# Softmax row maxima kept as two rows of the stacked queries, and masked attention on 192 of 256 columns

**Profile.** One profiled execution on the slowest core, in us unless ns is written; L12 is line 12 of the kernel. 1 busy time (PEld: TensorE's weight loads), 2 busy tenths in 40 slices (PEclk: granted clock), 3 DMA queues, 4 the chain that ended last, 5 costly groups with the idle time before them and its releaser, 6 DMA issues.

```text
span 5087.3 us, 65631 instructions
## 1 busy us (share of the span) xinstructions
PE 4352.3 (86%) x23112; PEld 3217.4 (63%) x23168; DVE 2520.8 (50%) x5668; ACT 1600.9 (31%) x2811; POOL 643.3 (13%) x534
## 2 busy tenths in 40 slices
PE   6788778887799999989999996777776999999995
PEld 4554555455466666666666664555555888888885
DVE  4444544445345455444555453444445555555556
ACT  2332323332333343333344331222222333333331
POOL 0000000000000000000000000000001333333332
PEclk8888888898889999999999996666666999999998
DMA  1000000000112221122221121100103000000000
GB/s 67 9 21 12 21 21 8 21 12 9 77 73 98 90 101 72 72 89 84 88 101 72 72 73 34 45 30 25 46 26 92 13 12 12 10 12 12 12 9 34
DMA packets 98406, 227.27 MB, mean 45 GB/s; under 512 B 15402, under 2 KB 61354, under 8 KB 90162
## 3 DMA queue, kind: packets, MB, share of 16 engines
q1 hardware_dynamic: 98354, 226.57, 12.7%
HBM read 196.63 MB, written 29.92 MB: 45 GB/s over the span
## 4 chain that ended last, share of the span: by engine, by line
issue 68%; PE 22%; POOL 3%; DMA 3%; DVE 1%; SPq 1%; POOLq 0%; ACT 0%; DVEq 0%; ACTq 0%
PE PS L1700 15%; PE PS L1711 8%; DMA x<-scratch_x 3%; POOL rstd L391 1%; POOL xb L1124 1%; POOL hvar L1615 1%; POOL xb L1116 0%; POOL xb L861 0%; SPq L897 0%; SPq L496 0%; DVE rr L1099 0%; DVE rr L1102 0%; DVE xn L384 0%; DVE xn L1069 0%; DVE xn L1070 0%
## 5 line engine op out<-in xcount | busy, mean ns | idle before, releaser
L331 DVE TENSOR_REDUCE neg_max<-PS 128x2 f32<-128x512 f32 x768 | 522.6, 691 | 357.1 <-PE PS L180 349.0
L295 ACT ACTIVATE prob<-PS 128x512 f32<-128x512 f32 x768 | 459.3, 598 | 602.2 <-PE PS L203 602.0
L391 POOL TENSOR_TENSOR rstd<-var_eps,minus_half 128x2 f32<-128x2 f32 (+1 forms) x136 | 103.8, 763 | 2984.3 <-DVE var_eps L380 2984.3
L1782 DVE SCALAR_TENSOR_TENSOR acc<-PS,route,acc 128x256 f32<-128x256 f32 x1088 | 451.3, 477 | 52.3 <-PE PS L1711 47.4
L1700 PE MATMUL PS<-x_high,w_high 128*128 128x512 f32 x1088 | 427.6, 393 | 27.7 <-DVEq L1801 27.7
L1823 POOL TENSOR_TENSOR h_low<-hidden_t,h_high 128x512 fp32r<-128x512 f32 x272 | 352.6, 1296 | 736.3 <-ACT h_high L1748 736.3
L1700 PE MATMUL PS<-x_low,w_high 128*128 128x512 f32 x1088 | 427.3, 393 | 0.0
L1700 PE MATMUL PS<-x_high,w_low 128*128 128x512 f32 x1088 | 423.9, 390 | 0.0
L196 PE MATMUL PS<-maxT,pick_head 128*128 128x512 f32 x768 | 421.1, 548 | 2.6
L1773 DVE TENSOR_TENSOR hidden_t<-silu_g,PS 128x512 f32<-128x512 f32 x272 | 187.3, 689 | 434.7 <-ACT silu_g L1746 434.7
L203 PE MATMUL PS<-stacked_q,stacked_k 64*128 64x256 f32 x1536 | 400.2, 342 | 0.0
(11 more groups left out here) (315 smaller groups left out, 7903.1 us busy)
## 6 DMA issues: line engine op xcount, KB each, us to landing
w_down<-in_f_down SPq DMA_DIRECT2D x32, 1408.0 KB, 9.6
w_up<-in_f_up SPq DMA_DIRECT2D x32, 1028.0 KB, 6.7
w_qkv<-in_f_qkv SPq DMA_DIRECT2D x32, 898.0 KB, 5.9
w_out<-in_f_out SPq DMA_DIRECT2D x32, 640.0 KB, 4.8
w_expert<-in_experts SPq DMA_DIRECT2D x34, 384.0 KB, 3.0
cT<-in_ctxT SPq DMA_DIRECT2D x16, 512.0 KB, 4.9
scratch_x<-y SPq DMA_DIRECT2D x16, 512.0 KB, 2.9
xT<-in_xT SPq DMA_DIRECT2D x8, 512.0 KB, 4.1
```

The lines of the kernel that those rows point to most:

```text
L295: act.activation(prob[:, n % PROBS, :, :].rearrange("p k q -> p (k q)"), PS[:, 2 + n % 2, :], ACT.Exp)\
L331: dve.tensor_reduce(neg_max[:, :, h], PS[:, h % 2, :].rearrange("p (q k) -> p q k", q=2), AX.X, ALU.max, negate=True).then_inc(a["max"].se ...
L1782: last = dve.scalar_tensor_tensor(out=acc[:, tile, :], in0=PS[:, 4 + 2 * (n % 2) + t // 2, (t % 2) * DIM:(t % 2 + 1) * DIM], scalar=route4 ...
```

**Old kernel.**

- time, median of 3: 5086.26 us
- profiled execution: time, span: 5089.15 us, 5087.3 us
- mean granted TensorE clock: 0.888
- TensorE, VectorE, ScalarE, GpSimd busy: 86%, 50%, 31%, 13%
- value matmuls of four units (L216), together: 1.07 us
- one attention of phase 2: first maximum, first exponential, exponential 20, last exponential start: 1903.55, 1914.51, 1938.30, 1955.14 us
- one attention of phase 1: first, 20th and last exponential start: 609.14, 636.25, 656.18 us

**Computes.**

```python
scores = einsum(q, k) * scale            # per head, 256 x 256
scores = where(|k - q| <= 64, scores, -inf)     # phase 1 only
out = softmax(scores) @ v
```

**Patch.** The row maxima are no longer added by a matmul of their own. Rows 48 and 49 of each 64-row stack of keys are set to 1 (a bias on the copy out of PSUM), and rows 48 and 49 of the stack of queries receive the high and the low part of the negated maxima, by two transfers for every eight units. The first product reads only 48 rows. The pick_head matmul and its matrix go, and LAG becomes 15. In phase 1 the two products, the masks, the maximum and the exponential cover only the 192 columns that the window can reach from each half of 128 rows; the probabilities are cleared once and the other 64 columns stay zero.

```diff
-LAG = 13
+LAG = 15
+STACK = 3 * HD
+        def reach(masked):
+            return (SEQ - WINDOW, WINDOW) if masked else (SEQ, 0)
         def scores(n, qt):
-                last = pe.matmul(PS[:, h % 2, qt * SEQ:(qt + 1) * SEQ],
-                                 stacked_q[r:r + 64, g, s * SEQ + qt * P:s * SEQ + (qt + 1) * P],
-                                 stacked_k[r:r + 64, g, s * SEQ:(s + 1) * SEQ], start=(mask is None),
+                last = pe.matmul(PS[:, h % 2, qt * span:(qt + 1) * span],
+                                 stacked_q[r:r + STACK, g, s * SEQ + qt * P:s * SEQ + (qt + 1) * P],
+                                 stacked_k[r:r + STACK, g, s * SEQ + qt * step:s * SEQ + qt * step + span], start=(mask is None),
         def open_scores_t(n):
                 if n % BATCH_UNITS == 0:
-                    pe.wait_ge(*a["maxT"](it, n // BATCH_UNITS + 1))
+                    pe.wait_ge(*a["maxrow"](it, 32 * (n // BATCH_UNITS + 1)))
                 if mask is not None:
-                    pe.matmul(PS[:, bank, :], identity16[:, :], mask[:, :, :], start=True, stop=False)
-                pe.matmul(PS[:, bank, :].rearrange("p (k q) -> p k q", k=2), pick_head[:, n % BATCH_UNITS, :],
-                          maxT[:, slot, :].unsqueeze(1).to_broadcast([P, 2, SEQ]), start=(mask is None), stop=False)
+                    pe.matmul(PS[:, bank, 0:2 * span], identity16[:, :], mask[:, :, :], start=True, stop=False)
         def scores_t(n, kt):
-                last = pe.matmul(PS[:, 2 + h % 2, kt * SEQ:(kt + 1) * SEQ],
+                last = pe.matmul(PS[:, 2 + h % 2, kt * span:(kt + 1) * span],
                                  stacked_k[r:r + 64, g, s * SEQ + kt * P:s * SEQ + (kt + 1) * P],
-                                 stacked_q[r:r + 64, g, s * SEQ:(s + 1) * SEQ], start=False, stop=(kt == 1))
+                                 stacked_q[r:r + 64, g, s * SEQ + kt * step:s * SEQ + kt * step + span], start=(mask is None),
+                                 stop=(mask is None or kt == 1))
         # stack of keys: the copy out of PSUM
+                    act.activation(dst[:, n // 2, :], PS[:, stack_bank(n), :], ACT.Identity, bias=ones_rows[:, :])
         # exponential and maximum on 2 * span columns
+                kept = prob[:, n % PROBS, 0:2 * (SEQ + step)].rearrange("p (k q) -> p k q", k=2)[:, :, 0:span]
+                act.activation(kept, PS[:, 2 + n % 2, 0:2 * span].rearrange("p (k q) -> p k q", k=2), ACT.Exp)
+                dve.tensor_reduce(neg_max[:, :, h], PS[:, h % 2, 0:2 * span].rearrange("p (q k) -> p q k", q=2), ...)
         # the turn of the maxima one step earlier, 16 rows instead of 128
-                if n % BATCH_UNITS == 1 and 1 < n < UNITS:
+                if n % BATCH_UNITS == 0 and 1 < n < UNITS:
                     turn_max(n // BATCH_UNITS - 1)
+        def sp_max_rows(sp, it, a):
+            half = BATCH_UNITS // 2
+            for b in range(BATCHES):
+                sp.wait_ge(*a["maxT"](it, b + 1))
+                s, g = b * BATCH_UNITS // HEADS, b * half % BLOCKS
+                for j in range(2):
+                    row = 64 * j + STACK
+                    sp.dma_start(stacked_q[row:row + 2, g:g + half, s * SEQ:(s + 1) * SEQ].bitcast(F32),
+                                 maxT[j * BATCH_UNITS:(j + 1) * BATCH_UNITS, b % 2, :].bitcast(F32))\
+                        .then_inc(a["maxrow"].sem, 16)
         # start of phase 1
+            dve.memset(prob[:, :, :], 0.0)
-            dve.tensor_copy(pick_head[:, :, :].rearrange("p h k -> p (h k)"), ...)
```

More of the change, by code:

```diff
@@ L79, in build @@
         eps6 = sb("eps6", [P, 1])
-        window_mask = sb("window_mask", [P, 2, SEQ], BF16)
+        window_mask = sb("window_mask", [P, 2, SEQ - WINDOW], BF16)
         causal_mask = sb("causal_mask", [P, 2, SEQ], BF16)
@@ L110, in build @@
         stack_k = sba("stack_k", [P, 2, 4, P], F32R)
-        pick_head = sba("pick_head", [P, BATCH_UNITS, P], F32R)
+        ones_rows = sba("ones_rows", [P, 1])
         V1 = sba("V1", [P, TILES, HEADS, 32])
-        prob = sba("prob", [P, PROBS, 2, SEQ])
+        prob = sba("prob", [P, PROBS, 2 * (SEQ + WINDOW)])
         neg_max = sba("neg_max", [P, 2, HEADS])
-        max_split = sba("max_split", [P, 2, P], F32R)
-        maxT = sba("maxT", [P, 2, SEQ], F32R)
+        max_split = sba("max_split", [P, 2, 2, 2, BATCH_UNITS // 2], F32R)
+        maxT = sba("maxT", [2 * BATCH_UNITS, 2, SEQ], F32R)
         outT = sba("outT", [P, 4, SEQ])
@@ L145, in attention_signals @@
                     (("input", 1), ("V1", 1), ("high", KT), ("low", KT), ("stacked", 2 * BLOCKS), ("q", BLOCKS), ("k", BLOCKS),
-                     ("scores", UNITS), ("max", UNITS), ("maxsplit", BATCHES), ("maxturned", BATCHES), ("maxT", BATCHES),
+                     ("scores", UNITS), ("max", UNITS), ("maxsplit", BATCHES), ("maxturned", BATCHES), ("maxT", BATCHES), ("maxrow", 32 * BATCHES),
                      ("scoresT", UNITS), ("exp", UNITS), ("pv", QUADS), ("outT", 2), ("outturned", 2), ("normed", 2),
@@ L152, in stack_bank @@
             return 2 + (n + 4) % 5
+        def reach(masked):
+            return (SEQ - WINDOW, WINDOW) if masked else (SEQ, 0)
         def pe_attention(pe, it, a, mask, project_out):
+            span, step = reach(mask is not None)
             def stack(g):
@@ L173, in open_scores @@
                 if mask is not None:
-                    pe.matmul(PS[:, n % 2, :], identity16[:, :], mask[:, :, :], start=True, stop=False)
+                    pe.matmul(PS[:, n % 2, 0:2 * span], identity16[:, :], mask[:, :, :], start=True, stop=False)
             def scores(n, qt):
@@ L187, in open_scores_t @@
             def open_scores_t(n):
-                bank, slot = 2 + n % 2, n // BATCH_UNITS % 2
+                bank = 2 + n % 2
                 if n % BATCH_UNITS == 0:
-                    pe.wait_ge(*a["maxT"](it, n // BATCH_UNITS + 1))
+                    pe.wait_ge(*a["maxrow"](it, 32 * (n // BATCH_UNITS + 1)))
                 if n >= 2:
@@ L217, in values @@
                                             (h // 4 % 2) * SEQ:(h // 4 % 2 + 1) * SEQ],
-                                         V1[:, 2 * s + kt, h, :], prob[:, n % PROBS, kt, :], start=(kt == 0), stop=(kt == 1))
+                                         V1[:, 2 * s + kt, h, :], prob[:, n % PROBS, kt * SEQ:(kt + 1) * SEQ], start=(kt == 0), stop=(kt == 1))
                 last.then_inc(a["pv"].sem, 1)
@@ L223, in turn_max @@
                 for qt in range(2):
-                    last = pe.transpose(PS[:, 7, qt * P:(qt + 1) * P], max_split[:, qt, :].bitcast(F32), identity[:, :])
+                    last = pe.transpose(PS[0:2 * BATCH_UNITS, 7, qt * P:(qt + 1) * P],
+                                        max_split[:, qt, :, :, :].rearrange("p j w g -> p (j w g)").bitcast(F32), identity[:, :])
                 last.then_inc(a["maxturned"].sem, 1)
@@ L257, in pe_attention @@
                         scores_t(t, half)
-                if n % BATCH_UNITS == 1 and 1 < n < UNITS:
+                if n % BATCH_UNITS == 0 and 1 < n < UNITS:
                     turn_max(n // BATCH_UNITS - 1)
                 if t >= 0:
-                    if n == UNITS + 2:
+                    if n == UNITS:
                         turn_max(BATCHES - 1)
@@ L284, in act_high, with act_attention @@
                 last.then_inc(a["high"].sem, 1)
-        def act_attention(act, it, a):
+        def act_attention(act, it, a, masked):
+            span, step = reach(masked)
             for n in range(2 * BLOCKS):
@@ L289, in act_attention @@
                 dst, done = ((stacked_q, "q"), (stacked_k, "k"))[n % 2]
-                act.activation(dst[:, n // 2, :], PS[:, stack_bank(n), :], ACT.Copy).then_inc(a[done].sem, 1)
+                if n % 2:
+                    act.activation(dst[:, n // 2, :], PS[:, stack_bank(n), :], ACT.Identity, bias=ones_rows[:, :])\
+                        .then_inc(a[done].sem, 1)
+                else:
+                    act.activation(dst[:, n // 2, :], PS[:, stack_bank(n), :], ACT.Copy).then_inc(a[done].sem, 1)
             for n in range(UNITS):
@@ L294, in act_attention @@
                     act.wait_ge(*a["pv"](it, (n - PROBS) // 4 + 1))
-                act.activation(prob[:, n % PROBS, :, :].rearrange("p k q -> p (k q)"), PS[:, 2 + n % 2, :], ACT.Exp)\
+                kept = prob[:, n % PROBS, 0:2 * (SEQ + step)].rearrange("p (k q) -> p k q", k=2)[:, :, 0:span]
+                act.activation(kept, PS[:, 2 + n % 2, 0:2 * span].rearrange("p (k q) -> p k q", k=2), ACT.Exp)\
                     .then_inc(a["exp"].sem, 1)
@@ L309, in act_attention, with dve_attention @@
             act_turned(act, oT, 5, 2, 2).then_inc(a["oT"].sem, 1)
-        def dve_attention(dve, it, a, q_scale, evacuate_values=None, between=None, keys=True):
+        def dve_attention(dve, it, a, q_scale, masked, evacuate_values=None, between=None, keys=True):
+            span, step = reach(masked)
```

(36 more changed lines are left out.)

**Effect.** Run time went up by 1.5%.

The changed kernel takes 5164.52 us (median of 4 runs, 5156.97 to 5168.14) against 5087.96 us before: 1.0149 times as long, 95% interval 1.0132 to 1.0167. It is 77 us slower, where 238 us less was forecast. The profiled execution has a span of 5155.2 us and a mean granted TensorE clock of 0.821, against 5087.3 us and 0.888 before.

A forecast was written before the change was run, and what follows sets the result against it. TensorE was taken to bound the loop while both products run side by side. 5086 - 185 (unmasked) - 65 (masked) + 2 (clearing probabilities) = 4838 us, stated as 4850 for a possibly lower clock; range 4775 to 4930 us.

The forecast's parts named there:

- 8 masked attentions: Masked phase: 0.25 us credited for the pick matmul and 0.1 for narrower masks per step, about 8 us an attention, 65 in 8.
- 16 unmasked attentions: Unmasked phase: dropping the pick matmul shortens steps, less the two added ones; net about 11.6 us an attention, 185 us in 16.
- a less busy TensorE may be granted a lower clock: Whole kernel: the reason given for saying 4850 us rather than the summed 4838 us.
- The two added steps ahead cost 1.6 us: Unmasked attention: the two added steps ahead take 1.6 us from the gain.
- The gain per step: Unmasked attention, both products side by side: some 0.9 us a step against 1.27 us.
- The 24.1 us: Unmasked attention before the change: time of 19 steps with both products, giving 1.27 us a step.
- 15.3 us for 17 of them: Unmasked attention, changed kernel: 17 steps with both products at 0.9 us each.
- 14 us were forecast: Unmasked attention after the last maximum: 15 steps at about 0.75 us and a stall of some 3 us, against 18.4 us.
- fewer columns to gain: Masked phase: 0.1 us credited for narrower masks; the narrower maximum and exponential held to be off the path.
- The way to slower that was named: 192-column score matmuls no faster or double time, maxima batches 3 us late in all 24 attentions: near 5150 us; slower 0.04.

**Why the prediction was wrong.**

4850 us was forecast, 5164.52 measured. The main cause of its being slower at all is the number that looked like an accessory, the lag between the two products, raised from 13 to 15 steps. Raised alone in the kernel before, it made that one 3.35% slower (5253.78 against 5084.19 us). Set back alone to 13 in the changed kernel, that one ran in 5009.22 us, 1.5% faster than before. The rest of the change is a gain of about 75 us, the lag a loss of about 150 us.

The lag is only half of the miss. With the lag of 13 the kernel is still about 160 us over the forecast. The periods from attention to attention show where, in us against the kernel before:

| | forecast | changed kernel, lag 15 | the same, lag 13 |
|---|---|---|---|
| 8 masked attentions | -65 | -27 | -117 |
| 16 unmasked attentions | -185 | +88 | +40 |

**The first step that failed: the 12 us for "a less busy TensorE may be granted a lower clock".** The mechanism was named and its size was missed. Without the pick matmul the mean clock of the phase with the unmasked attentions fell from 0.97 to 0.81, with the lag of 13 still to 0.82. With nothing but the pick matmul taken out of the kernel before it fell to 0.86. In that run the clock dropped to half in all 16 unmasked attentions behind a wait of 1.7 us, in which TensorE waits ahead of unit 23 for ScalarE's copy of the first outputs; before, it did so in one of 16. So of the 185 us forecast for these attentions, the pick matmul alone brought 25. With the whole change and the lag of 13 they became a loss of 40: the attention is 1.9 us shorter than before, but the stretch between two attentions 4.3 us longer, at a clock of 0.88 instead of 0.96. Which other part of the change took the 65 us between these two was not found; the 48 rows changed nothing in these attentions with the lag of 15. The two levels are 0.50 and 1.00. The Trainium skill, "TensorE: Matmul & The Clock Gate", Part 1, says that the default state is the throttled one and that activity releases it; the traces agree on the levels.

**The second step that failed: "The two added steps ahead cost 1.6 us".** The part ahead of the first exponential did grow by just that, from 14.4 to 16.0 us in an unmasked attention. What was missed is what a longer lag does to the clock. It shortens the stretch in which both products run side by side, from 19 to 17 steps, and lengthens the stretches with one product. In the kernel before, the clock fell early in 7 of the 16 unmasked attentions and came back after some 7 us (10 in one). With the lag of 15 alone it fell early in 15 of 16, for 10 us in most, and in the same 15 again at the wait ahead of unit 23, to stay at 0.50 to the end: the part behind the last maximum took 27.5 instead of 18.1 us, with steps of 1.45 instead of 0.85 us and unchanged instructions. One unmasked period of that run kept the full clock and took 107.1 us, against 106.0 us at best in the kernel before; the others took 119.4 us or more.

In the changed kernel the lag works in another place. There 90 us of its cost lie in the masked attentions: with the lag of 15 their clock is 0.78 up to the last maximum and 0.70 behind it, with 13 it is 1.00 in both, in all eight. In the kernel before, the same lag cost the masked attentions nothing. So what a lag costs depends on what else runs, and why it tips the clock is not shown. With the lag of 15 the wait ahead of unit 23 stands behind six units of one product (17 to 22) rather than four (19 to 22); that was read from the code and not tried apart. The change also turns the maxima one or two steps earlier, and TensorE waits 39.1 us in all for their split, which it did not do before. That was not tried apart either.

**The gain per step was right at full clock, but taken from a slow example.** 0.9 us a step was forecast where both products run; where the clock was full, four steps took 3.3 us, 0.83 each. The 24.1 us that the forecast set against it as the time before, for 19 steps, are of an attention in which the clock had fallen for a while, and the starts given for it make 23.8. The mean of the 16 attentions is 22.1 us, which alone takes 32 us from the gain. In the changed kernel these steps, forecast at 15.3 us for 17 of them, took 18.6 us at a mean clock of 0.66. Behind the last maximum 14 us were forecast; it took 23.8 us, and 18.3 with the lag of 13.

**What removing the pick matmul alone is worth: 117 us, where the whole change was to give some 240.** With it alone taken out of the kernel before (the maxima are then not subtracted) the kernel took 4974.51 us against 5091.71. A masked attention fell from 161.4 to 150.2 us a period at clock 0.94 to 1.00, 8 x 11.2 = 89 us, more than the 65 us forecast for the whole change there; an unmasked one from 108.2 to 106.7 us only, 16 x 1.6 = 25 us, since the clock fell to 0.79 up to the last maximum and 0.67 behind it. The masked part was under-forecast, the unmasked one far over.

**Fewer rows were taken to cost nothing and fewer columns to gain; with the lag of 15 they cost some 20 us each.** The first product on 64 instead of 48 rows brought the changed kernel from 5164.52 to 5140.46 us, masked attention on 256 instead of 192 columns to 5144.61 us. Each raised the clock of the masked attention up to the last maximum from 0.78 to 1.00. With the lag of 13 that clock is 1.00 anyway, so what they are worth there is open.

**The way to slower that was named did not happen.** It had the transfers of the maxima 3 us late for every eight heads, and narrow matmuls that run no faster or take double time. In the changed kernel no wait of TensorE is put down to these transfers; even at the lag of 13 its matmuls waited 11.8 us in all for them. Narrow matmuls did start a little closer together. The price of this way was also added up too low: 8 x 20 and 4 x 24 x 3 us on top of 4838 us make 5286, not 5150. That the measured 5164.52 us lies near 5150 is luck.

**Putting the lost load back did not help.** With an idle 512-column matmul in the place of the pick matmul the changed kernel took 5314.37 us. The clock of the masked attentions returned to 0.98 and 1.00, and their period was 156.9 instead of 158.0 us in spite of the added work. The phase of the unmasked ones stayed at 0.83, with 124.3 instead of 113.7 us a period. So there the missing load alone did not hold the clock down.

**What to carry to other kernels.**

A change of pipeline depth is a change of load: where TensorE's work overlaps in the middle and thins out at both ends, try the shorter lag first and accept small waits (11.8 us here) rather than lengthen the thin ends (about 150 us here). When TensorE work is removed, forecast its gain at both clock levels, take the time before as a mean over all iterations and not from one, and read the granted clock in windows of a few us around every wait of the kernel before. A clock that falls and recovers in 7 iterations of 16, or one period in 15 that takes 118.5 instead of 106 to 109 us, shows that there is little margin. Test accessories of a change (a lag, a width, a row count, the step at which a helper runs) one at a time.

**What the runs showed of the hardware.**

TensorE can be recorded as busy throughout and stay at half clock: with the lag of 15 alone in the kernel before, 4.00 of 4.00 us busy in each window of 4 us from 1980 to 1996 us, at 0.50, while it ran the transposed scores of one unit at a time, the value matmuls and the pick matmul. In the kernel before, with both products side by side, a stretch at 0.50 from 1916 us on was followed by full clock at 1924 us. The recorded ends of matmuls are modelled, so a full record does not say how full the array was.

A small change of shape can tip the clock: with the lag of 15 and 192 columns, 48 for 64 rows in the first product, with nothing else changed, took the clock of the masked attention from 1.00 to 0.78 between its first exponential and its last maximum, in all eight; with the lag of 15 and 48 rows, 192 for 256 columns did the same. With the lag of 13, 48 rows and 192 columns it was 1.00. Whether the rows and columns themselves count or the shift in time was not separated.

A 512-column pick matmul between 64-row matmuls takes 0.42 us to the next start (1927.28 to 1927.70 us in the kernel before), while 512-column matmuls in a row start about 0.23 us apart. "TensorEngine Tiling (Array Packing)", Key Properties, in the Trainium skill says that changing the tiling mode drains the engine. The 0.2 us more behind the pick matmul agree with that; they were not told apart from other reasons, such as the loads of the next stationary operand.

At full clock, pairs of score matmuls in opposite 64-row halves start 0.19 us apart with 192 columns (changed kernel with the lag of 13) and 0.22 us apart with 256 (kernel before): a quarter fewer columns saved about an eighth.
